# Relative attention: the shift of the scores through DRAM replaced by 32 SBUF-to-SBUF moves per four heads

## What was changed

"rel" now goes by units of four heads. Queries are laid into block-diagonal operands, so that one 128-row tile of scores holds, for each of the four heads, 32 query rows; each partition owns a run of 16 neighbouring query rows of one head, and the runs of one piece lie 8 partitions apart. The matmuls of the scores use all 128 rows of the array. Since the shift by one row stays inside a partition's own run, except for its last row, three small moves bring the row behind each run, and the shifted scores are made by 32 moves from `padded` to `score` inside SBUF, each of four partitions with 32 KB, all started by GpSimd. The tile `x` serves as one of the two `score` buffers; values and outputs travel through DRAM. The transposed probabilities go back into `probs` instead of a buffer of their own. The value matmuls take four heads in turn instead of two. Numbers of tiles, exponentials, transposes and value matmuls are unchanged.

```diff
+RUN = S // SLOT
+EIGHT = SLOT // GROUP
+V_W = HD + 1
+V_ROW = TILES * HEADS * V_W
...
-                    act.activation(qu[par][:].rearrange("d (r p) -> d r p", r=TILES),
-                                   q_ps[par][:].rearrange("d (p r) -> d r p", r=TILES),
+                    act.activation(qu[par][:].rearrange("d (f i r) -> d f i r", f=2, r=RUN // 2),
+                                   q_ps[par][:].rearrange("d (i f r) -> d f i r", f=2, r=RUN // 2),
...
-                    dve.tensor_tensor(rows_at(v_all, b), v_ps[par][:], bv[:], ALU.add).then_inc(v_done, 1)
+                    wait_apart(dve, stored_qk[par], STORES + (b - par) * (STORES // 2), ln.passed)
+                    for g in range(HEAD_GROUPS):
+                        last = dve.tensor_tensor(values[par][:, g, :, :, 0:HD], group_of(v_ps[par], g),
+                                                 group_of(bv, g), ALU.add)
+                    last.then_inc(v_done, 1)
...
+def head_queries(dram, b, h, half):
+
+    return bass.AP(tensor=dram.tensor, offset=b * (HEADS * PARTS * S) + h * (PARTS * S) + half * (S // 2),
+                   ap=[[S, PARTS], [EIGHT * RUN // 2, GROUP], [1, EIGHT * RUN // 2]])
...
+    STEPS = HEAD_GROUPS * RUN // 2
+    UNIT = RUN // 2
     T_LAG, PV_LAG, BACK_LAG, OUT_LAG = 2, 3, 4, 5
-    UNIT = 2 * TILES
-    LOADS = 2 * GROUP
-    V_W = HD + 1
     ACT_COPIES = (3,)
+    PIECES = [(2 * far + near) * EIGHT + 4 * half + i for i in range(4) for near in range(2) for far in range(2)
+              for half in range(2)]
...
-        queries = [ph.sb(f"queries{g}", [P, S], F32R) for g in range(HEAD_GROUPS)]
-        keys = [ph.sb(f"keys{g}", [P, S], F32R) for g in range(HEAD_GROUPS)]
+        u_queries = [ph.sb(f"u_queries{k}", [P, RUN // 2 * P], F32R) for k in range(2)]
+        s_queries = [ph.sb(f"s_queries{k}", [P, RUN // 2 * P], F32R) for k in range(2)]
+        keys = [ph.sb(f"keys{i}", [P, S], F32R) for i in range(2)]
         pos = ph.sb("pos", [P, HEAD_GROUPS, S], F32R)
-        values = [ph.sb(f"values{g}", [P, TILES, GROUP, V_W]) for g in range(HEAD_GROUPS)]
-        padded = [[ph.sb(f"padded{i}{c}", [P, TILES, PAD_W]) for c in range(2)] for i in range(2)]
-        score = [[ph.sb(f"score{i}{c}", [P, TILES, S]) for c in range(2)] for i in range(2)]
+        values = [ph.sb(f"values{i}", [P, TILES, GROUP, V_W]) for i in range(2)]
+        padded = [ph.sb(f"padded{i}", [P, RUN + 1, PAD_W]) for i in range(2)]
+        other_score = ph.sb("other_score", [P, RUN * S])
+        score = [x[:].rearrange("p (r e) -> p r e", r=RUN), other_score[:].rearrange("p (r e) -> p r e", r=RUN)]
+        score_runs = [x, other_score]
+        probs = ph.sb("probs", [P, RUN, S])
         neg_max = ph.sb("neg_max", [P, 8])
-        probsT = [[ph.sb(f"probsT{i}{c}", [P, S]) for c in range(2)] for i in range(2)]
         own = ph.sb("own", [P, S])
         inv_sum = ph.sb("inv_sum", [P, TILES, GROUP, 1])
+        out_rows = ph.sb("out_rows", [P, TILES, HEADS, HD])
...
+        def partitions_of(piece):
+
+            first = piece // EIGHT * SLOT + piece % EIGHT
+            return slice(first, first + (GROUP - 1) * EIGHT + 1, EIGHT)
+
+        def run_of(i, piece):
+
+            return score_runs[i][partitions_of(piece), :]
+
+        def shifted_run_of(i, piece):
+
+            flat = padded[i][:].rearrange("p r e -> p (r e)")
+            return flat[partitions_of(piece), S - RUN * piece:S - RUN * piece + RUN * S]
+
+        def wait_for_run(eng, b, g):
+
+            wait_apart(eng, u_copied, UNIT * (b * HEAD_GROUPS + g) + UNIT, passed)
+            wait_apart(eng, wrap_moved[g % 2], 16 * uses(b, g) + 16, passed)
+            if not (isinstance(b, int) and b * HEAD_GROUPS + g < 2):
+                wait_apart(eng, max_done, RUN * (b * HEAD_GROUPS + g - 1), passed)
+
+        def diagonal(queries, h):
+
+            return queries[h * SLOT:(h + 1) * SLOT, :].rearrange("k (a h m) -> k a h m", a=GROUP, h=GROUP)[:, :, h, :]
...
+                def load_queries(dst, loaded, b, g, half):
                     for h in range(GROUP):
-                        rows = slice(h * SLOT, h * SLOT + PARTS)
-                        sp.dma_start(queries[g][rows, :].bitcast(F32), head_parts(scratch["q"], b, g * GROUP + h))\
-                            .then_inc(operands_loaded[g], 16)
-                        sp.dma_start(keys[g][rows, :].bitcast(F32), head_parts(scratch["k"], b, g * GROUP + h))\
-                            .then_inc(operands_loaded[g], 16)
-
-                def store_unshifted(b, m, c):
-                    wait_apart(sp, u_copied, b * STEPS + m * TILES + 2 * c + 2, passed)
-                    sp.dma_start(padded_rows(scratch, 2 * m + c), padded[m % 2][c][:].rearrange("p r e -> p (r e)"))\
-                        .then_inc(u_stored[m % 2][c], 16)
-
-                def load_shifted(b, m, k):
-                    for c in range(2):
-                        wait_apart(sp, u_stored[m % 2][c], 16 * uses(b, m) + 16, passed)
-                        sp.dma_start(score[m % 2][c][:, 2 * k:2 * k + 2, :].rearrange("p r e -> p (r e)"),
-                                     shifted_rows(scratch, 2 * m + c, 2 * k)).then_inc(shift_loaded[m % 2][c][k], 16)
+                        sp.dma_start(diagonal(dst[half], h)[0:PARTS].bitcast(F32),
+                                     head_queries(scratch["q"], b, g * GROUP + h, half)).then_inc(loaded[half], 16)
+
+                def load_keys(b, g):
+                    for h in range(GROUP):
+                        sp.dma_start(keys[g % 2][h * SLOT:h * SLOT + PARTS, :].bitcast(F32),
+                                     head_keys(scratch["k"], b, g * GROUP + h)).then_inc(keys_loaded[g % 2], 16)
+
+                def load_values(b, g):
+                    sp.dma_start(values[g % 2][:].rearrange("p t h c -> p (t h c)"), group_values(scratch, b, g))\
+                        .then_inc(values_loaded[g % 2], 16)
+
+                def move_behind(b, g):
+                    wait_apart(sp, u_copied, UNIT * (b * HEAD_GROUPS + g) + 1, passed)
+                    for first, n in ((0, P - 16), (P - 16, 15)):
+                        sp.dma_start(padded[g % 2][first:first + n, RUN, 1:PAD_W],
+                                     padded[g % 2][first + 1:first + 1 + n, 0, 1:PAD_W]).then_inc(behind_moved[g % 2], 16)
+
+                def move_wrapped(b, g):
+                    wait_apart(sp, behind_moved[g % 2], BEHIND_MOVES * uses(b, g) + BEHIND_MOVES, passed)
+                    sp.dma_start(padded[g % 2][EIGHT - 1:P - SLOT:EIGHT, RUN, 1:PAD_W],
+                                 padded[g % 2][SLOT:P:EIGHT, 0, 1:PAD_W]).then_inc(wrap_moved[g % 2], 16)
+
+                def store_outputs(b):
+                    wait_apart(sp, o_done, HEAD_GROUPS * b + HEAD_GROUPS, passed)
+                    sp.dma_start(x_by_rows(scratch["o"], b, 1).rearrange("p b e -> p (b e)"),
+                                 out_rows[:].rearrange("p t h c -> p (t h c)")).then_inc(o_stored, 16)
...
+                def unit(b, g):
+                    N = b * HEAD_GROUPS + g
+                    first = isinstance(b, int) and N == 0
+                    if unit_after(b, g, 2):
+                        wait_apart(sp, u_ready, UNIT * (N + 2), passed)
+                        load_queries(u_queries, u_queries_loaded, *unit_after(b, g, 2), 1)
+                    if not first:
+                        wait_apart(sp, s_ready, RUN * N, passed)
+                    load_queries(s_queries, s_queries_loaded, b, g, 1)
+                    if unit_after(b, g, 1):
+                        load_keys(*unit_after(b, g, 1))
+                    if unit_after(b, g, 2):
+                        move_behind(*unit_after(b, g, 2))
+                    if unit_after(b, g, 1):
+                        if not first:
+                            wait_apart(sp, pv_ready, TILES * N, passed)
+                        load_values(*unit_after(b, g, 1))
+                    if unit_after(b, g, 2):
+                        move_wrapped(*unit_after(b, g, 2))
+                    if g == 1 and has_previous(b):
+                        store_outputs(b - 1)
+                    if unit_after(b, g, 1):
+                        wait_apart(sp, s_ready, RUN * N + RUN // 2, passed)
+                        load_queries(s_queries, s_queries_loaded, *unit_after(b, g, 1), 0)
+                    if unit_after(b, g, 3):
+                        wait_apart(sp, u_ready, UNIT * (N + 2) + UNIT // 2, passed)
+                        load_queries(u_queries, u_queries_loaded, *unit_after(b, g, 3), 0)
...
+                def move_pieces(b, g):
+                    wait_for_run(pool, b, g)
+                    for piece in PIECES:
+                        pool.dma_start(run_of(g % 2, piece), shifted_run_of(g % 2, piece))\
+                            .then_inc(pieces_moved[g % 2], 16)
...
+                def unshifted(b, g, z, c):
+                    M = b * HEAD_GROUPS + g
```

(144 more changed lines are left out.)

137 lines of the change are left out of this document (70 added, 67 removed).

## The program it belongs to

```python
def heads(t):
    return t.reshape(B, S, H, P).transpose(0, 2, 1, 3)
q, k, val = heads(x @ Wq + bq), heads(x @ Wk + bk), heads(x @ Wv + bv)
pos = (_sinusoid_pos_emb(S, D) @ Wp + bp).reshape(S, H, P).transpose(1, 0, 2)
content_score = jnp.einsum('bhsp,bhtp->bhst', q + u, k)
pos_score = jnp.einsum('bhsp,htp->bhst', q + v, pos)
# _relative_shift
pos_score = jnp.pad(pos_score, ((0, 0), (0, 0), (0, 0), (1, 0)))
pos_score = pos_score.reshape(b, h, s + 1, s)[:, :, 1:, :].reshape(b, h, s, s)
weights = jax.nn.softmax((content_score + pos_score) / jnp.sqrt(jnp.float32(P)), axis=-1)
out = jnp.einsum('bhst,bhtp->bhsp', weights, val).transpose(0, 2, 1, 3).reshape(B, S, D)
return out @ Wo + bo
```

## Where the time went without the edit

| what | value |
|---|---|
| time, median of 3 runs | 3728.97 us (3709.16 to 3771.85) |
| profiled execution, its own time | 3736.12 us |
| span of its profile | 3734.3 us |
| PE busy / DVE / ACT / POOL | 3119.3 us (84%) / 2730.6 us (73%) / 2204.8 us (59%) / 855.2 us (23%) |
| mean granted TensorE clock | 0.892 |
| DMA, all queues | 822.97 MB, mean 220 GB/s |
| `shift_scratch<-rel_padded` | 256 transfers of 1026.0 KB, 13.3 us to landing |
| `rel_score<-shift_scratch` | 512 transfers of 512.0 KB, 13.9 us to landing |
| first and last transposes of "rel" | 1477.7 us and 3157.8 us |

### One profiled run, no edit

How to read it: one execution, slowest core, us unless ns; L and a number is a source line. 1 busy time by engine, 2 the same in 40 slices (tenths; PEclk the granted TensorE clock), 3 DMA queues, 4 the chain that set the end, 5 groups by cost and what they waited for, 6 DMA issues and landing times. The chain is left out here.

```text
span 3734.3 us, 77649 instructions
## 1 busy us (share of the span) xinstructions
PE 3119.3 (84%) x22900; PEld 2316.6 (62%) x22900; DVE 2730.6 (73%) x7967; ACT 2204.8 (59%) x3242; POOL 855.2 (23%) x942
## 2 busy tenths in 40 slices
PE   7996779957999355989898899899888998579994
PEld 6883358846788232656566666666565665467883
DVE  7887968867777463777777777777677776577774
ACT  3443324425777223777777777777777775156772
POOL 2221211147466410000000000000000000574664
PEclk9996679967999686999999999999999998679997
DMA  9202000011477577999999999999999996113776
GB/s 387 89 0 104 0 12 0 0 38 46 125 246 245 186 225 258 351 337 326 335 318 345 332 346 348 341 341 319 323 329 320 326 356 231 57 46 114 245 246 222
DMA packets 261568, 822.97 MB, mean 220 GB/s; under 512 B 50401, under 2 KB 85233, under 8 KB 225010
## 3 DMA queue, kind: packets, MB, share of 16 engines
q1 hardware_dynamic: 243058, 781.22, 62.4%
q0 software_dynamic: 18176, 37.52, 2.8%
HBM read 433.76 MB, written 384.83 MB: 219 GB/s over the span
## 5 line engine op out<-in xcount | busy, mean ns | idle before, releaser
L2035 DVE CUSTOM_DVE_ANT_0 rel_score<-rel_s,rel_score 128x512 f32<-128x512 f32 x1024 | 702.1, 686 | 434.8 <-PE rel_s L1916 202.4
L1992 ACT ACTIVATE rel_score<-rel_score,rel_neg_max 128x512 f32<-128x512 f32 x1024 | 735.2, 724 | 254.3 <-DVE rel_neg_max L2035 248.2
L2043 DVE COPY rel_probsT<-rel_tps 128x512 f32<-128x512 f32 x896 | 616.3, 688 | 25.6 <-PE rel_tps L1926 23.3
L1985 ACT COPY rel_padded<-rel_u 128x1024 f32<-128x1024 f32 x512 | 516.4, 1009 | 198.8 <-PE rel_u L1907 195.8
L1926 PE MATMUL rel_tps<-all_ident,rel_score 128*128 128x128 f32 x4096 | 591.7, 290 | 0.2 <-ACT rel_score L1992 0.2
L1926 PEld LDWEIGHTS rel_tps<-all_ident,rel_score 128*128 128x128 f32 x4096 | 463.9, 146 | 172.5 <-issue 161.1
L1942 PE MATMUL rel_o<-rel_probsT,rel_values 128*9 128x128 f32 x8192 | 567.1, 283 | 0.0
L1916 PE MATMUL rel_s<-rel_keys,rel_queries 32*128 32x512 f32 x1024 | 363.7, 515 | 153.9 <-DVE rel_neg_max L2035 93.5
L1907 PE MATMUL rel_u<-rel_pos,rel_queries 32*128 32x512 f32 x1024 | 436.7, 483 | 40.9 <-DMA rel_keys<-k_scratch 24.2
L1942 PEld LDWEIGHTS rel_o<-rel_probsT,rel_values 128*9 128x9 f32 x8192 | 364.5, 93 | 141.7 <-issue 85.0
L1880 POOL COPY rel_values<-attv_v_all 128x128 f32 (+1 forms) x64 | 18.8, 296 | 1611.2 <-PE rel_o L1942 1611.2
(11 more groups left out here) (353 smaller groups left out, 5600.1 us busy)
## 6 DMA issues: line engine op xcount, KB each, us to landing
shift_scratch<-rel_padded SPq DMA_DIRECT2D x256, 1026.0 KB, 13.3
rel_score<-shift_scratch SPq DMA_DIRECT2D x512, 512.0 KB, 13.9
moe1a_w<-w_rows_scratch SPq DMA_DIRECT2D x78, 512.0 KB, 4.8
moe1b_w<-w_rows_scratch SPq DMA_DIRECT2D x78, 512.0 KB, 4.8
expert_rows_scratch<-moe0a_zeros SPq DMA_DIRECT2D x24, 1397.5 KB, 36.2
q_scratch<-qkv_q_parts SPq DMA_DIRECT2D x48, 256.0 KB, 2.9
k_scratch<-qkv_k_parts SPq DMA_DIRECT2D x48, 256.0 KB, 3.4
rel_queries<-q_scratch SPq DMA_DIRECT2D x256, 48.0 KB
```

The costliest lines, as they stand in the source:

```text
L1985: act.copy(padded[m % 2][c][:, 2 * half:2 * half + 2, 1:PAD_W], u_ps[:].rearrange("p (r e) -> p r e", r=2)).then_inc(u_copied, 1)
L1992: act.activation(rows, rows, ACT.Exp, bias=neg_max[:, s % 4 * 2 + c:s % 4 * 2 + c + 1], scale=-1.0).then_inc(p_done, 1)
L2035: dve.tensor_tensor_reduce(rows, s_ps[c][:], rows, 1.0, 3.0e38, ALU.add, ALU.min, accum_out=neg_max[:, s % 4 * 2 + c:s % 4 * 2 + c + 1])\
L2043: dve.tensor_copy(probsT[s % 2][c][:], t_ps[c][:]).then_inc(t_copied[c], 1)
```

## Timing with the edit

Change in run time: +45.9%.

The changed kernel took 5441.32 us (median of 10 runs, 5417.05 to 5465.72) against 3730.44 us (10 runs): a ratio of 1.459, with a 95% interval of 1.455 to 1.463. The forecast was 3600 us, within 3490 to 4080.

What follows compares the result with a forecast made beforehand. The prediction took TensorE, with dependencies between engines, to bound a unit near 23.3 us once DMA bandwidth stopped binding; 3729 - 190 + 60 gave about 3600 us, between 3490 and 4080.

Steps and rivals of the forecast that it cites:

- The step that failed: Relative attention: 4.2 MB a unit inside SBUF at 341 GB/s takes 12 us plus short rows, so DMA bandwidth stops binding.
- The short rows: Operand transfers in the relative attention, given some microseconds a unit on top of 12 us.
- The rival that was named: Attention: 32 GpSimd starts bound a unit; at 0.9 us each, 32 us a unit, kernel near 4150 us; slower: 0.38.
- The terms for TensorE: Attention step: four score matmuls about 0.23 us each, values 0.5 to 0.98 us; step 2.5 to 2.9 us.
- its own row, ten in 2.43 us: Ten full-array matmuls of the expert layer in 2.43 us, the source for about 0.23 us each.
- 190 less 60: Attention saves 190 us, 3.0 us a unit; longer first fill, operand clearing, DRAM values and outputs, output loads cost about 60.
- the forecast's term: About 60 us against the saving: longer fill before the first unit, operand clearing, values and outputs through DRAM, output loads.

## Looking back

### Why the prediction was wrong

The prediction took the change for a relief of the DMA engines, saw TensorE as the next bound at about 23.3 us per unit of four heads, and came to 3600 us; the kernel took 5441 us.

**The main cause.** A move of four partitions with one contiguous row of 32 KB each ran on four DMA engines, and every move on the same four. In the changed kernel never more than four such rows were under way, each for 1.22 us, while up to 38 moves were unfinished; in a pause in which nothing else worked the sixteen engines were used to 0.27, at 109 GB/s. A unit's 128 rows so need 39 us, where the whole unit took 26.3 us before. With each row split into four of 8160 B, and nothing else in the moves changed, they spread over more engines, up to 19 rows were under way, and the kernel took 3766 us, 0.994 of the kernel before (it leaves 32 B of each 8 KB unshifted).

**The second part.** Operand loads from SyncE were held up while the moves drained: four query loads took 23 us to issue at such a time and 2.2 without a move under way. TensorE waited for them, the next unit's scores and moves were late in turn, and a unit grew to 52.4 us. With queries loaded only once, and the moves untouched, a unit took 42.0 us and the kernel 4805 us (1.271 of the kernel before). So of the 26.1 us that a unit lost, about 15.7 go with the pace of four engines and 10.4 with the starved loads; the 42.0 us are from a chip on which the kernel before was 1.4% slower, so the split can be off by some 0.6 us. That the loads wait on the very engines of the moves fits, but no record names the engine.

**The step that failed** is the term "even at the same 341 GB/s that is 12 us and some microseconds of short rows, so DMA bandwidth should stop binding". The rate was that of the kernel before, whose transfers go over 128 partitions and fill the engines (DMA share 0.99); it was carried over to moves of four partitions. Their rate was 109 GB/s, and 4.2 MB at that rate are 39 us. The short rows got "some microseconds", by their own length; that they could wait behind the moves stood nowhere, and this cost the other 10 us. Reading from the diff how many partitions and rows one move has would have shown four engines as a possibility; 341 x 4 / 16 = 85 GB/s, an estimate from the rate before, would have been the bound to work with.

The Trainium skill has this in "DMA: Bandwidth & Descriptors", section "Why a DMA increments its semaphore by 16 and not by 1": a transfer uses as many engines as the largest number up to 16 that divides the size of the slowest dimension on both sides, so four partitions give four. On which four, the page says that GpSimd's transfers rotate over the engines, with an exception on trn2 for some direct copies, in which each of the 16 takes a sixteenth of the partitions, rounded up. This trace disagrees with the rotation, since rotating moves would have had more than four rows under way, and fits the exception, by which four partitions would lie on the same four engines each time; the page's count by partitions doesn't explain the move of four partitions with four rows each, which went to more than four.

**The rival that was named** in the prediction put slower down to GpSimd's starts, at 0.9 us each. It was the wrong mechanism: a start took 0.518 us, 32 took 16.3 us, and with moves of 64 B in place of 32 KB, the 32 starts kept, the kernel took 3659 us (0.968). The chance of 0.38 for slower rested on this alone, and so the range ended at 4080 us.

**What held.** The terms for TensorE: full-array score matmuls 0.24 us apart (forecast 0.23, though its own row, ten in 2.43 us, gives 0.24), the values 0.5 us a step (forecast 0.5 to 0.98). With the moves reduced to 64 B a unit took 24.6 us (forecast 23.3), and the kernel 3659 us, 3.2% or 123 us less than the kernel before in the same job, where the forecast had 190 less 60, or 130 us. That nearness is in part luck. By the traces (the one before is from the faster job) the attention gained 111 us, not 190, and the later start and the tail cost 34, not 60. In the changed kernel as it is these two cost 62 us, 48 and 14, which is the forecast's term, but with the first moves at the rate of four engines. With the moves spread over more engines, by splitting rows or as 32 moves of 16 partitions with 8 KB (3789 us, ratio 1.0001), even that was mostly used up: the unit took 26.2 and 26.6 us.

**Not settled.** Why splitting each row in four spreads a move is open, and so is whether short rows on the same four engines would have spared the operand loads: the split changed both at once. With 8 moves of 16 partitions and 32 KB rows the kernel took 4581 us, with the same rows split in four 4452 us. Row length explains only the difference of these two. Rows ran at half speed in both (2.62 us for 32 KB), and what slowed them was not tried. The Trainium skill, "SBUF — State Buffer", section "Door 1: The DMA port swizzle", gives a port to partitions by their number; by its formula 16 partitions that lie 8 apart reach only 8 of 16 ports, two on each. That this doubles a row's time is an estimate from that page; the trace agrees in the number, but no run here varied the ports alone. By itself it doesn't separate these runs from the one of 3789 us, which moves the same sets of 16 partitions. There the starts were spread over 15.2 us instead of 4, and rows of 8 KB took 0.46 us in the median, where a quarter of 1.22 is 0.31 and the eight moves with split rows had 0.67.

### What to carry to other kernels

For each transfer, count the partitions and rows it names before giving it a bandwidth: total bytes over full bandwidth was a price only for the transfers that reached all DMA engines (341 GB/s against 109). A transfer that fills a few engines can also delay another queue's small loads, as here, so look for a DMA share far below 1 while engines wait for DMA, and for DMA issues that take many times their usual length. Before replacing a round trip that saturates the DMA engines, find the time of the kernel with it gone altogether; here it was 3% below, which no way of moving could beat with the rest of the kernel as it is.

### What the runs showed of the hardware that was not expected

- Moves from GpSimd with 4 partitions and one 32 KB row each kept at four rows under way, with 32 moves started in 16.3 us and up to 38 unfinished; the same partitions with four rows of 8160 B each had up to 19 rows under way and took the kernel from 5441 to 3766 us.
- One row of 32 KB from SBUF to SBUF took 1.22 us when four ran at once and 2.62 us when sixteen did, in moves of 16 partitions lying 8 apart: 27 and 12.5 GB/s a row.
- A start of a plain move from GpSimd took 0.518 us with 4 rows, 0.483 us with 16 rows of 8 KB and 0.563 us with 16 rows of 8160 B on four partitions, about half of the 0.96 us of an indirect one with 128 rows in the kernel before.
